# Attention and expert block: value projection moved ahead of the tap turns, its uncentred path replaced by mean columns, taps in halves, residual on VectorE

### Which function is being tuned?

```python
def reference(x, ...):                         # x: (8, 32, 16, 16) float32
    # _L0_conv_ref: deformable attention on xn = _gn(x), 2 groups of 16 channels, 4 heads of 8 channels
    q = conv1x1(xn, wq)
    off = einsum(w_off, gelu(normalise(depthwise5x5_stride4(q)) * ln_w))      # (B*G, 3, 4, 4)
    pos = tanh(off[:, :2]) / 4 + ref_points;  dm = sigmoid(off[:, 2])
    xs = grid_sample(xn, pos) * dm                                            # 16 keys a group
    k, v = conv1x1(xs, wk), conv1x1(xs, wv)
    attn = einsum('bcm,bcn->bmn', q, k) * scale
    bias = grid_sample(rpe, (query_points - pos) * 0.5)                       # (B*nH, 256, 16)
    out = einsum('bmn,bcn->bcm', softmax(attn + bias), v)
    x = x + conv1x1(out, wo)
    t = tokens(x)                                                             # (8, 256, 32)
    u = _ln_t(t);  t = t + softmax(u @ u.T) @ u
    u = _ln_t(t);  t = t + _L1_ffn_ref(u, ...)     # 16 experts, each taking the top 8 tokens
    return from_tokens(t)
```

### What was edited?

The values are projected right behind the keys and copied by ScalarE ahead of the first exponential. The plain products `vo` and `convolve` go; instead every centred operand gets four more columns that carry the channel mean of each image, and GpSimd adds the mean back to the centred tokens (`x_tok`), which TensorE transposes. The tap products and their transposes are done by halves, in an order by half. The products of zeros ahead of the sampling go from 20 to 6. The centred output weights are laid out by GpSimd earlier. The identity product for the residual goes, and VectorE adds it to both halves of the result.

```diff
-    "xn_ready": 45, "off_ready": 22, "off_blk_ready": 28, "w_smp_ready": 20, "xs_ready": 8,
+    "xn_ready": 45, "off_ready": 22, "off_blk_ready": 28, "w_smp_ready": 6, "xs_ready": 8,
+PX = P + B4
-    ("shut", P), ("center_c", P))
+    ("shut", P), ("center_c", PX))
-    put("center_c", np.eye(P) - (p[:, None] // C == p[None, :] // C) / C)
+    mean_c = (p[:, None] // C == np.arange(B4)[None, :]) / C
+    put("center_c", np.concatenate([np.eye(P) - np.repeat(mean_c, C, axis=1), mean_c], axis=1))
...
-        woblk_c = sb("woblk_c", [P, G, B, C])
-        vo_c = sb("vo_c", [P, G, NT, B4 * C])
-        ln_c = sb("ln_c", [P, NHALF, B, C])
+        woblk_c = sb("woblk_c", [P, G, NT, PX])
+        vo_c = sb("vo_c", [P, G, NT, PX])
+        ln_c = sb("ln_c", [P, NHALF, NT, PX])
+        x_tok = sb("x_tok", [P, NHALF, NT, P])
-        att_ps = [bank(2 + h, B * C) for h in range(NHALF)]
+        att_ps = [bank(2 + h, NT * PX).rearrange("p (t x) -> p t x", t=NT) for h in range(NHALF)]
-        vo_ps = bank(5).rearrange("p (g t j) -> p g t j", g=G, t=NT)
-        voc_ps = bank(4).rearrange("p (g t j) -> p g t j", g=G, t=NT)
+        voc_ps = [bank(4 + g, NT * PX).rearrange("p (t x) -> p t x", t=NT) for g in range(G)]
...
-        def tap(engine, product, g, window, shift, weights, x0=0):
+        def tap(engine, product, g, h, window, shift, weights, x0=0):
             return engine.tensor_tensor(
-                product[:, g, :, :, x0:], window[:, :, x0 + shift:IMG + shift].rearrange("p (y h) x -> p h y x", h=HG),
-                weights[:, g, x0:].unsqueeze(1).unsqueeze(1).to_broadcast([P, HG, IMG, IMG - x0]), ALU.mult)
+                product[:, g, :, 8 * h:8 * h + 8, x0:],
+                window[:, 16 * h:16 * h + 16, x0 + shift:IMG + shift].rearrange("p (y h) x -> p h y x", h=HG),
+                weights[:, g, x0:].unsqueeze(1).unsqueeze(1).to_broadcast([P, HG, 8, IMG - x0]), ALU.mult)
+
+        def by_image(a):
+            return a[:, :, 0:P].rearrange("p t (b c) -> p t b c", c=C)
...
# GpSimd
-            for g in range(G):
-                blocks(woblk[:, g].unsqueeze(1), wkvo[:, 2, g].unsqueeze(1), 1, C).then_inc(wkvo_ready, 1)
             nc.gpsimd.tensor_tensor(
                 gate_blk[:, :, :, :], ...).then_inc(gate_blk_ready, 1)
+            pool.wait_ge(wo_c_ready, 1)
+            image = same_b.rearrange("p (t b) -> p t b", t=NT)
+            for g in range(G):
+                nc.gpsimd.tensor_tensor(
+                    by_image(woblk_c[:, g]), wo_c[:, g].unsqueeze(1).unsqueeze(1).to_broadcast([P, NT, B4, C]),
+                    image.unsqueeze(3).to_broadcast([P, NT, B4, C]), ALU.mult).then_inc(wkvo_ready, 1)
...
-            tap(nc.gpsimd, left, 0, win, -1, tap_prev, 1).then_inc(part_ready[0], 1)
-            tap(nc.gpsimd, right, 0, win, 1, tap_next).then_inc(part_ready[0], 1)
-            tap(nc.gpsimd, here, 0, win, 0, tap_here).then_inc(part_ready[0], 1)
-
-            pool.wait_ge(wo_c_ready, 1)
+            for h in range(NHALF):
+                tap(nc.gpsimd, left, 0, h, win, -1, tap_prev, 1).then_inc(part_ready[0], 1)
+                tap(nc.gpsimd, right, 0, h, win, 1, tap_next).then_inc(part_ready[0], 1)
+                tap(nc.gpsimd, here, 0, h, win, 0, tap_here).then_inc(part_ready[0], 1)
             for g in range(G):
-                blocks(woblk_c[:, g].unsqueeze(1), wo_c[:, g].unsqueeze(1), 1, C).then_inc(wkvo_ready, 1)
+                nc.gpsimd.tensor_scalar(woblk_c[:, g, :, P:PX], image, wo_sum[:, g:g + 1], 1.0 / C, ALU.mult,
+                                        ALU.mult).then_inc(wkvo_ready, 1)
             pool.wait_ge(d_rec_ready, 1)
             by_denominator(nc.gpsimd, 0).then_inc(d_prob_ready[0], 1)
+            for h in range(NHALF):
+                pool.wait_ge(ln_c_ready, h + 1)
+                nc.gpsimd.tensor_tensor(
+                    by_image(x_tok[:, h]), by_image(ln_c[:, h]),
+                    ln_c[:, h, :, P:PX].unsqueeze(3).to_broadcast([P, NT, B4, C]), ALU.add).then_inc(x_tok_ready, 1)
# ScalarE
             copy_heads(0, k_ready)
+            act.wait_ge(v_done, 1)
+            copy_heads(1, v_ready)
             act.wait_ge(d_sub_ready, 1)
             nc.scalar.activation(d_exp[:, 0], d_sub[:, 0], ACT.Exp).then_inc(d_exp_ready, 1)
-            act.wait_ge(v_done, 1)
-            copy_heads(1, v_ready)
...
-            nc.scalar.activation(vo_c[:, :, :, :], voc_ps, ACT.Copy).then_inc(vo_copied, 1)
+            nc.scalar.activation(
+                vo_c[:, :, :, :].rearrange("p g t x -> p g (t x)"),
+                ps[:, 2048:3072].rearrange("p (g x) -> p g x", g=G)[:, :, 0:NT * PX], ACT.Copy).then_inc(vo_copied, 1)
...
-            act.wait_ge(vo_done, 2)
-            nc.scalar.activation(vo[:, :, :, :], vo_ps, ACT.Copy).then_inc(vo_copied, 1)
...
-            act.wait_ge(y_done, 2)
-            nc.scalar.activation(y_sb[:, 1, :], y_ps[1], ACT.Copy).then_inc(act_step, 1)
-            act.wait_ge(act_step, 1)
+            act.wait_ge(y_ready, 2)
             act.dma_start(out[1], y_sb[:, 1, :]).then_inc(stored, 16)
# TensorE
             project(0).then_inc(k_done, 1)
+            project(1).then_inc(v_done, 1)
...
-            pe.wait_ge(part_ready[0], 1)
-            for h in range(NHALF):
-                turn_on(left, 0, h, start=True)
-            pe.wait_ge(part_ready[0], 2)
-            for h in range(NHALF):
-                turn_on(right, 0, h)
+            for n, part in enumerate((left, right, here)):
+                pe.wait_ge(part_ready[0], n + 1)
+                turn_on(part, 0, 0, start=(n == 0))
+            pe.wait_ge(part_ready[1], 1)
+            turn_on(here, 1, 0)
             pe.wait_ge(k_ready, HG)
             by_keys(0)
-            pe.wait_ge(part_ready[1], 1)
-            turn_on(here, 1, 0)
-            pe.wait_ge(part_ready[0], 3)
-            turn_on(here, 0, 0)
+            pe.wait_ge(part_ready[0], 4)
+            turn_on(left, 0, 1, start=True)
             pe.wait_ge(part_ready[1], 2)
+            turn_on(here, 1, 1)
+            pe.wait_ge(part_ready[1], 3)
             turn_on(right, 1, 0).then_inc(logits_done, 1)
-            turn_on(here, 1, 1)
             by_keys(1)
+            pe.wait_ge(part_ready[0], 5)
+            turn_on(right, 0, 1)
+            pe.wait_ge(part_ready[0], 6)
             turn_on(here, 0, 1)
+            pe.wait_ge(part_ready[1], 4)
             turn_on(right, 1, 1).then_inc(logits_done, 1)
-            project(1).then_inc(v_done, 1)
...
-            for outputs, blk in ((voc_ps, woblk_c), (vo_ps, woblk)):
-                for g in range(G):
-                    for t in range(NT):
-                        last = mm(outputs[:, g, t], kv[:, 1, g, t].rearrange("p k j -> p (k j)"),
-                                  blk[:, g, B4 * t:B4 * t + B4].rearrange("p b o -> p (b o)"),
-                                  start=True, stop=True)
-                last.then_inc(vo_done, 1)
+            for g in range(G):
+                for t in range(NT):
+                    last = mm(voc_ps[g][:, t], kv[:, 1, g, t].rearrange("p k j -> p (k j)"), woblk_c[:, g, t],
+                              start=True, stop=True)
+            last.then_inc(vo_done, 1)
...
-            def convolve(t, g):
-                return mm(conv_ps[:, t].rearrange("p (h m) -> p h m", h=NHALF), vo[:, g, t], prob_t[:, :, g, t],
-                          start=(t == 0 and g == 0), stop=(g == G - 1), skip_group_check=True)
...
-            pe.wait_ge(vo_copied, 2)
-            for g in range(G):
-                convolve(0, g)
-            turn_c(0)
+            pe.wait_ge(ln_c_ready, 1)
+            turn_half(ct_ps, ln_c, 0)
             keep_busy("t1_ready", 5)
             turn_t1(0)
             keep_busy("t1_second", 5)
             turn_t1(1)
-            convolve(1, 0)
-            turn_c(1).then_inc(c_turned, 1)
+            pe.wait_ge(ln_c_ready, 2)
+            turn_half(ct_ps, ln_c, 1).then_inc(c_turned, 1)
...
-            convolve(1, 1).then_inc(conv_done, 1)
+            for h in range(NHALF):
+                pe.wait_ge(x_tok_ready, h + 1)
+                last = turn_half(conv_ps, x_tok, h)
+            last.then_inc(conv_done, 1)
...
-            pe.wait_ge(res_ready, 1)
-            mm(y_ps[1], ident, res_t[:, 1], start=True, stop=False, skip_group_check=True)
# VectorE
-            tap(nc.vector, here, 1, table_ps[1], 0, tap_here).then_inc(part_ready[1], 1)
-            dve.wait_ge(part_ready[1], 1)
-            link(nc.vector.copy_predicated(
-                row_ps[1][:, :, 0:IMG], tap_next[:, 1].bitcast(U32).unsqueeze(1).to_broadcast([P, IMG * HG, IMG]),
-                row_ps[1][:, :, 2:IMG + 2]))
-            tap(nc.vector, right, 1, row_ps[1], 0, tap_both).then_inc(part_ready[1], 1)
+            for h in range(NHALF):
+                tap(nc.vector, here, 1, h, table_ps[1], 0, tap_here).then_inc(part_ready[1], 1)
+            for h in range(NHALF):
+                rows = slice(16 * h, 16 * h + 16)
```

(79 more changed lines are left out.)

### Where does the old version spend its time?

How to read it: one execution, slowest core, us unless ns; L and a number is a source line. 1 busy time by engine, 2 the same in 40 slices (tenths; PEclk the granted TensorE clock), 3 DMA queues, 4 the chain that set the end, 5 groups by cost and what they waited for, 6 DMA issues and landing times.

```text
span 58.2 us, 1490 instructions
## 1 busy us (share of the span) xinstructions
PE 51.4 (88%) x599; PEld 42.4 (73%) x599; DVE 36.9 (63%) x95; ACT 30.1 (52%) x68; POOL 18.4 (32%) x41
## 2 busy tenths in 40 slices
PE   3999998899699998999999998979999998979720
PEld 3999887695468976899898986727588675867500
DVE  3458189790858989959994046739268866785320
ACT  0802005396999395104744785297984639801020
POOL 6012289847588889960060000000000000000000
PEclk9999999999999999999999999999999999999998
DMA  0699931110000000000000000000000000000013
GB/s 0 150 244 229 275 117 46 46 49 7 0 0 0 11 0 0 0 0 0 0 0 0 0 0 11 0 11 0 0 0 11 0 0 0 0 0 0 0 46 134
DMA packets 3926, 2.02 MB, mean 35 GB/s; under 512 B 2640, under 2 KB 3792, under 8 KB 3920
## 3 DMA queue, kind: packets, MB, share of 16 engines
q1 hardware_dynamic: 1424, 1.37, 8.4%
q10 hardware_dynamic: 2496, 0.57, 4.5%
HBM read 1.67 MB, written 0.26 MB: 33 GB/s over the span
## 4 chain that ended last, share of the span: by engine, by line
PE 61%; POOL 13%; DVE 11%; ACT 7%; issue 4%; DVEq 0%; ACTq 0%; POOLq 0%
PE ps L686 12%; PE ps L816 4%; PE ps L837 4%; PE ps L767 3%; PE ps L895 3%; PE ps L878 3%; PE ps L787 3%; DVE taps L1081 3%; PE ps L696 2%; PE ps L900 2%; POOL w_smp L486 2%; ACT e_tok L627 2%; POOL right L391 2%; POOL left L391 2%; DVE off L1083 2%
## 5 line engine op out<-in xcount | busy, mean ns | idle before, releaser
L686 PE MATMUL ps<-zeros 128*128 128x128 bf16 x145 | 12.1, 248 | 1.0 <-DVE zeros L1058 1.0
L686 PEld LDWEIGHTS ps<-zeros 128*128 128x128 bf16 x145 | 10.9, 114 | 1.5 <-DVE zeros L1058 1.0
L512 ACT ACT_TABLE_LOAD x4 | 5.1, 1283 | 1.7 <-PEq L1297 1.7
L627 ACT ACTIVATE e_tok<-ps,cst 128x512 f32<-128x512 f32 (+1 forms) x6 | 4.5, 827 | 1.5 <-PE ps L878 1.5
L1112 DVE COPY_PREDICATED ps<-over,ps 128x608 f32<-128x608 uint32 (+1 forms) x4 | 3.1, 776 | 0.7 <-PE ps L739 0.7
L739 PE MATMUL ps<-rpe_blk,minus_hat_rel 128*32 128x168 f32 x64 | 2.8, 316 | 0.5 <-DVE minus_hat_rel L1108 0.5
L739 PEld LDWEIGHTS ps<-rpe_blk,minus_hat_rel 128*32 128x32 f32 x64 | 2.0, 141 | 1.3 <-issue 0.9
L895 PE MATMUL ps<-e_tok,t 128*32 128x128 f32 (+1 forms) x48 | 2.8, 310 | 0.0
L1161 DVE TENSOR_REDUCE ln_ss<-ln_sq 128x8 f32<-128x264 f32 x2 | 0.9, 428 | 3.0 <-ACT ln_sq L607 3.0
L440 POOL TENSOR_TENSOR wblk<-wts,cst 128x256 f32<-128x256 f32 x3 | 1.9, 627 | 2.5 <-DMA wts<-weights 2.5
L878 PE MATMUL ps<-t_t 32*128 32x256 f32 x32 | 2.3, 398 | 0.4 <-ACT e_tok L627 0.4
(11 more groups left out here) (189 smaller groups left out, 128.6 us busy)
## 6 DMA issues: line engine op xcount, KB each, us to landing
w_sb<-weight ACTq DMA_DIRECT2D x1, 256.0 KB, 6.3
w_sb<-weight SPq DMA_DIRECT2D x1, 256.0 KB, 5.0
x_nat<-x_rows SPq DMA_DIRECT2D x8, 32.0 KB
wts<-weights SPq DMA_DIRECT2D x1, 192.5 KB, 4.4
cst<-shape_consts SPq DMA_DIRECT2D x1, 192.0 KB, 3.6
x_sb<-x_rows SPq DMA_DIRECT2D x1, 128.0 KB, 2.8
x_sb<-x_rows ACTq DMA_DIRECT2D x1, 128.0 KB, 2.9
cst<-shape_consts SPq DMA_DIRECT2D x1, 128.0 KB, 4.7
```

Source lines behind the costliest of these rows:

```text
L512: nc.scalar.add_instruction(mybir.InstLoadActFuncSet(name=nc.get_next_instruction_name(), act_func_set_id=functions, ins=[], outs=[]))
L627: return nc.scalar.activation(dst, scores, ACT.Exp, bias=const("bound"))
L686: mm(bank(n_bank, P), zeros[:, :], zeros[:, :], start=True, stop=True)
```

### What were the times without the change?

| | |
|---|---|
| median of 3 runs | 60.8 us (59.95 to 61.2) |
| profiled execution | 59.95 us, its span 58.2 us |
| TensorE busy | 51.4 us, 88% |
| VectorE busy | 36.9 us, 63% |
| ScalarE busy | 30.1 us, 52% |
| GpSimd busy | 18.4 us, 32% |
| chain that ended last | TensorE 61%, GpSimd 13%, VectorE 11%, ScalarE 7% |
| granted TensorE clock | 0.997 of full speed |

### What did the forecast say?

TensorE and VectorE bound the tap stage, then the softmax chain on VectorE and GpSimd, then one chain behind the first attention. Gains 0.25 + 0.1 + 0.25 = 0.6 us off 60.8 gave 60.2 us, between 59.3 and 61.0.

### Did it help?

New time over old: 1.018, so slower.

The changed kernel is slower. The median of its 12 executions is 60.73 us, that of 12 of the kernel before in the same comparison 59.6 us; the ratio is 1.018 (95% interval 1.015 to 1.022), about 1.1 us. The forecast was 60.2 us after 60.8, a gain of 0.6 us. The changed kernel's executions come in two kinds, eight of 60.4 to 60.9 us and four near 61.9 us; the kernel before had eight of 59.3 to 60.0 us and four of 60.7 to 61.2 us, and the ratio compares the eight faster ones of each. The time lies inside the forecast's range (59.3 to 61.0 us) by luck, because the kernel before took 59.6 us this time and not 60.8.

A forecast was written before the change was run, and what follows sets the result against it.

The forecast's parts named there:

- The gains that it expected in front of the end, 0.35 us: Ahead of the last stage: 0.25 us by the end of softmax and attention, plus 0.1 us in the layer norm.
- Sampling earlier by 0.17 us: Sampling stage: with fewer products of zeros, xs waits only for the second w_smp and begins near 20.76 instead of 20.93.
- Logits earlier by 0.15 us: Tap stage: the value projection (0.9 us) only changes places, filling TensorE during the taps; both logits come about 0.15 us earlier.
- The 0.4 us expected for halved taps: Tap stage: VectorE pays some 0.4 us more for halved taps, but has room before its first maximum.
- Softmax and attention products 0.25 us earlier: Softmax chain hardly shortens; transposes start at 30.5 instead of 30.7; with small extras, 0.25 us gained by the stage's end.
- The idle stretch was forecast well: Ahead of the probability transposes: TensorE will idle about 1.7 us, as the removed work lay beside the softmax chain.
- 0.1 us for a clean pipeline and the vanished copy: Attention stage: the clean pipeline and the vanished vo copy may add 0.1 us of gain.
- the 0.05 us charged to 132 columns: Attention stage: operands widened to 132 columns cost 0.05 us.
- Layer norm 0.1 us: Between token transposes and scores one convolve product falls, but scores also wait for the copy of t1; 0.1 us gained.
- End 0.25 us: Last weights' product waited until 53.55 behind the identity product, with the Gelu done at 53.26; removing it gains 0.25 us.
- The clock: Strongest way to a slower kernel: TensorE's longer idle stretches lower the granted clock, giving 62 us; over 2% slower, chance 0.1.
- the fewer zeros before the sampling: Ahead of the sampling: named beside the 1.7 us idle as a stretch that could lower the granted clock.

### Why was the prediction wrong?

**The main cause.** The changed kernel loses 1.1 us (60.6 against 59.5 us), and most of it is TensorE's clock at its lower level (1.2 instead of 2.4 GHz) under the last two products. In a trace of 60.82 us the clock fell 0.2 us behind their start; they took 1.89 us instead of 1.13, and the result was in place 0.75 us later than in the kernel before. In a trace of the changed kernel with 14 more products of zeros in its layer norm stage (60.52 us) the clock fell ahead of them; they took 2.08 us, and the result came 0.95 us later. The remaining 0.15 to 0.35 us of the 1.1 were not found in any stage.

The change had taken the identity product for the residual out of the last stage: TensorE's busy time in the 2.45 us from the first expert products on went from 2.20 to 1.76 us. With the old end put back alone, the last products took 1.13 us and two of four executions took 59.61 and 59.71 us, 0.9 to 1.0 us less, with everything else of the change in place; the other two took 61.0 and 61.1 us. But the thinner end is one of two conditions. With the changed end kept and 28 products of zeros put into the 1.8 us in which TensorE waits for the softmax, 25 us earlier, two of four executions kept full clock and took 59.52 and 59.69 us, and a third had a clock of 0.985. With both thin places, none of the 16 executions of the changed kernel had a mean clock above 0.964.

The slower executions (61.8 to 61.9 us) lose the clock a second time: behind those 1.8 us, because the plain value products and the value projection no longer stand there. The sixteen attention products then take 3.31 instead of 2.04 us, and the transposes 1.47 instead of 1.20.

**The step that failed.** The forecast counted the removal of the identity product as 0.25 us of gain at the end, and its sum had no term for the clock. The runs showed 0.15 us of gain in that wait and 0.75 to 0.95 us lost behind it, in the last products at half clock. The gains that it expected in front of the end, 0.35 us, did not come either.

**The starting point was unsure.** The forecast took its 0.6 us off 60.8 us, the median of three executions (59.95, 60.8 and 61.2 us), but read its rows from the one of 59.95 us. In later comparisons executions of the kernel before at 60.8 to 60.9 us had clocks of 0.962 to 0.964, those near 59.5 us clocks near 1.0. So 60.8 us was probably a time with the clock partly lost; the clocks of those first two slower executions aren't on record.

What each part of the change was worth shows when stages are counted from VectorE's first product on the queries, in executions with full clock up to the row (us):

| from the first query product to | before | changed, 28 zeros in the idle stretch | changed (the faster kind) | changed, values projected late |
|---|---|---|---|---|
| start of the first maximum | 18.19 | 18.32 | 18.31 | 17.88 |
| first exponential of the second attention | 30.45 | 30.57 | 30.55 | 30.13 |
| Gelu of the experts | 45.59 | 45.72 | 45.69 | 45.27 |
| start of the last products | 47.04 | 47.01 | 46.99 | (clock lost) |
| result in place | 48.59 | 48.61 | 49.34 | (clock lost) |

**Sampling earlier by 0.17 us: right.** The sampled input of the keys and values (xs) starts 13.54 us behind the first query product before and 13.36 us in the changed kernel with 28 zeros in the idle stretch.

**Logits earlier by 0.15 us: wrong, they come 0.13 us later.** In order of time this is the first step that failed. The forecast let the value projection fill TensorE while the taps are made and took the rest to run without waiting. But once the taps come in halves the first ones are there early, and the projection's 0.9 us stand in front of them. With the projection back behind the turns the first maximum starts 0.45 us earlier, and two of four executions took 59.17 and 59.29 us, with clocks of 1.0 and 0.985. The kernel before with its projection moved the same way got its maximum 0.3 us later. The 0.4 us expected for halved taps on VectorE were 0.18 us (2.26 us for the halves, 2.08 us in whole pieces).

**Softmax and attention products 0.25 us earlier: wrong.** The idle stretch was forecast well (1.7 us, measured 1.8). But the 0.13 us are carried through unchanged up to the second attention. The predicted 0.1 us for a clean pipeline and the vanished copy didn't appear, and of the 0.05 us charged to 132 columns the attention products show 0.02: 2.04 us with 132, 2.02 us with 128.

**Layer norm 0.1 us: wrong, nothing.** From the first maximum to the first exponential of the second attention it is 12.26 us before and 12.25 us in the changed kernel with 28 zeros. The removed product stood beside the copy of the tokens, on which the scores wait.

**End 0.25 us: the wait did shorten, by less, and the clock was left out.** From the Gelu's end to the start of the last weights' products there were 0.29 us and now 0.14 us; that gives 0.15 us. In all, the last products start 0.03 us earlier than before, and VectorE's two additions end 0.02 us later than the old pair: with 28 zeros in the idle stretch the change is worth nothing (ratio 1.004, interval 0.996 to 1.011).

**The clock: named as the other side, with too small a chance and not at the end.** The forecast gave a kernel slower by over 2% one chance in ten and named two places: the idle stretch ahead of the transposes, at 62 us, and the fewer zeros before the sampling. The first costs the clock in some executions only: in 8 of 14 when the kernel before was given the same stretch. The second is not it: with the 20 zeros back the changed kernel still took 60.8 to 61.8 us. It didn't look at the end, which cost the clock in the trace of the faster kind (its other executions show about the same mean clocks, 0.951 to 0.963).

The Trainium skill, on the page TensorE: Matmul & The Clock Gate, in Part 1, says that in three measured kernels the clock gate's ratio was only ever full or half, and that the throttled state is the default, released by TensorE's activity. The traces agree on the two levels: 1.00 and 0.50 in all stretches that don't hold a change of level. The first fall stands behind 1.8 us without work; the second behind a stretch that was still busy for 1.76 of 2.45 us.

**What stays open.** Whether it is the lack of work that loses the clock at the end is argued and not shown: no run put products of zeros in the identity product's place. In five traces with the changed end and the clock lost there, the fall came between 1.2 us ahead of the last products' start and 0.2 us behind it. In the earliest, with the values projected late, it came at 52.4 us, about 0.4 us behind the point where the identity product used to begin, so little missing work can have decided there. With the old end put back the clock fell too, near 56.6 us, but the last products had ended at 55.2 us. So the old end may delay the fall rather than prevent it.

The end doesn't lose the clock by itself alone either: where the idle stretch was filled with zeros or shortened by projecting the values late, seven of 12 executions with the changed end had spans of 57.4 to 58.0 us and clocks of 0.983 or more. Why work 25 us earlier has a say in the end isn't shown. The kernel before lost the clock now and then as well (in four of its 15 executions in the last two comparisons, clocks of 0.962 to 0.964, 60.8 to 60.9 us); where, no trace shows. A kernel with both places filled wasn't run.

### What carries over to other kernels?

Work that TensorE does off the critical path isn't always free to remove: in a kernel tuned to stay at full clock it may be what holds the clock, so for each product that goes, write down what TensorE does in its place, at the end of the kernel too, and price the products behind it at the lower level. Moving work ahead of a wait pays only while the wait is still there; when the same change shortens the wait, the moved work stands in front of the critical path. And before explaining a slower kernel from one trace, take a second: here the first one showed two falls of the clock, and the more striking one was not the one that set the measured ratio.

### What did the runs show of the hardware?

- An idle stretch of 1.8 us of TensorE, behind more than 20 us at full clock, was followed by a lost clock in some executions and not in others (in the kernel before with that stretch 8 lost it and 6 kept it, by their mean clocks). It took effect late: in one trace TensorE worked again from 30.34 us and the clock fell near 31.15 us; it was back near 34.55 us.
- At the end the clock fell though TensorE had been busy for 1.76 of the 2.45 us ahead of the last products; with 28 zeros 25 us earlier the same 1.76 us kept it (1.00 up to 57.8 us). The busy time just ahead of a fall doesn't tell whether it comes.
- Halving an operation cost more on GpSimd than on VectorE: two halves of a tap took 0.76 us on VectorE against 0.69 us in one piece, and three pairs on GpSimd took 3.92 us from first start to last end against 3.48 us for three whole ones.
